# Router and experts in one block, with the first products ahead of the routing weights

### Which function is being tuned?

```python
logits = x @ router_w.T                              # (T, 64)
probs = softmax(logits)
topk_w, topk_idx = top_k(probs, 8)
topk_w = topk_w / sum(topk_w, axis=-1, keepdims=True)
combine = zeros((T, 64)).at[tok, topk_idx].add(topk_w)
for gw, uw, dw, cw in experts:                       # cw: a column of combine
    hidden = silu(x @ gw.T) * (x @ uw.T)
    acc = acc + cw[:, None] * (hidden @ dw.T)
```

### What was edited?

`route` is gone as a block of its own: its steps stand inside `experts`, so the engines pass from one part to the other through semaphores alone. The logits use two banks in place of eight. The token rows are split into high and low parts in two halves. TensorE does gate and up of the first half of slab 0 before it transposes the routing weights. The weights of slab 0 reach all rows by two products with a matrix of zeros and ones (`first_rows`); slabs from 1 on still go through memory. Two scalings of eight tiles each are now one instruction each. VectorE, not GpSimd, writes the zeros that clear the accumulators, and the clearing is done in two parts. The diff, cut to its core (of `route`, removed as a whole, nothing is shown):

```diff
         @block.sync
         def _(sp):
-            load_cw(sp, 0, 0)
+            for u in range(2):
+                load_weights(sp, io, f, u, u, first_in)
+            sp.wait_ge(moved, 2)
+            for k in range(CW_COPIES):
+                sp.dma_start(cw_rows.rearrange("(e k) t -> k e t", k=CW_COPIES)[k], cwT[:, :]).then_inc(stored, 16)
+            sp.wait_ge(stored, 16 * CW_COPIES)
             load_cw(sp, 1, 1)
...
         @block.tensor
...
-            pe.wait_ge(zeroed, 1)
-
-            for a in acc:
-                pe.matmul(a[:, :], zeros[:, :], x_hl[0][:, 0, 0:512], start=True, stop=True)
+            def clear(h):
+                for a in acc[2 * h:2 * h + 2]:
+                    pe.matmul(a[:, :], zeros[:, :], x_hl[0][:, 0, 0:512], start=True, stop=True)
+
+            for n in range(TILES):
+                for i in range(CI):
+                    ins = pe.matmul(logits[n], t.yT[:, i, n * P:(n + 1) * P], w.router[:, i, :],
+                                    start=(i == 0), stop=(i == CI - 1))
+                if n % HALF_TILES == HALF_TILES - 1:
+                    ins.then_inc(routed, 1)
+            pe.wait_ge(high_or_exp, 2)
+            pe.wait_ge(x_low, 1)
             gate_up(0, 0, True)
+            pe.wait_ge(chosen, 1)
+            for n in range(TILES):
+                ins = pe.transpose(bank[n // 4][0:EXPERTS, (n % 4) * P:(n % 4 + 1) * P], prob[:, n, :], c.ident[:, :])
+                if n % 4 == 3:
+                    ins.then_inc(turned, 1)
+            pe.wait_ge(moved, 2)
+            for h in range(2):
+                pe.matmul(bank[2 + h][:, :], first_rows[:, :], cwT[:, 512 * h:512 * h + 512], start=True, stop=True
+                          ).then_inc(turned, 1)
+            clear(0)
+            pe.wait_ge(x_low, 2)
             gate_up(1, 1, True)
+            pe.wait_ge(cw_first, 2)
+            clear(1)
             down(0, 0)
...
         def _(act):
...
+            for h in range(2):
+                act.activation(x_hl[0][:, :, 512 * h:512 * h + 512], t.yT[:, :, 512 * h:512 * h + 512], ACT.Copy, scale=XS
+                               ).then_inc(high_or_exp, 1)
+            for n in range(TILES):
+                if n % HALF_TILES == 0:
+                    act.wait_ge(neg_ready, n // HALF_TILES + 1)
+                act.activation(prob[:, n, :], logits[n], ACT.Exp, bias=neg[:, n:n + 1], accum_out=den[:, n:n + 1]
+                               ).then_inc(high_or_exp, 1)
             split_weights(0, 0, 0, True)
             split_weights(1, 1, 0, True)
+            act.wait_ge(turned, 2)
+            act.activation(cwT[:, 512:1024], bank[1][0:EXPERTS, :], ACT.Copy).then_inc(moved, 1)
+            for h in range(2):
+                act.wait_ge(turned, 2 + h + 1)
+                act.activation(cw[0][:, 512 * h:512 * h + 512], bank[2 + h][:, :], ACT.Copy).then_inc(cw_first, 1)
             for r in range(2):
                 unit(r, r, True)
...
             def unit(q, r, loads, first=False):
                 u, h = (r // 2) % 2, r % 2
-                if h == 0:
+                if first:
+                    dve.wait_ge(cw_first, h + 1)
+                elif h == 0:
                     dve.wait_ge(cw_in[u], 16 * CW_ROWS * loads)
...
+            low_rows(0)
+            dve.wait_ge(high_or_exp, 2 + TILES)
+            then(dve.reciprocal(den[:, :], den[:, :]))
+            then(dve.tensor_tensor(prob[:, :, :], prob[:, :, :], den[:, :].unsqueeze(2).broadcast_to([P, TILES, EXPERTS]), ALU.mult))
             split_weights(0, 0)
+            for n in range(TILES):
+                done.inc(dve.max(top[:, n, :], prob[:, n, :]))
...
+            then(dve.tensor_tensor(prob[:, :, :], prob[:, :, :], sum8[:, :].unsqueeze(2).broadcast_to([P, TILES, EXPERTS]), ALU.mult))
+            dve.sem_inc(chosen, 1)
+            dve.wait_ge(turned, 1)
+            dve.tensor_copy(cwT[:, 0:512], bank[0][0:EXPERTS, :]).then_inc(moved, 1)
+            low_rows(1)
             split_weights(1, 1)
             for r in range(2):
                 unit(r, r, 1, True)
```

More of the change, by code:

```diff
@@ L1680 @@
 WS, XS, HS = 64.0, 64.0, 16.0
[L1683 to L1767, removed]
@@ L1774, in load_weights, with experts @@
     sp.dma_start(f.wd[u][:, :], io["downT"][one].rearrange("o w d -> (o w) d")).then_inc(done, 16)
-def experts(nc, io, t, f, cw_rows, bank):
+def experts(nc, io, c, t, w, f, cw_rows, bank):
     acc = bank[0:4]
@@ L1804, in experts @@
         zeros = sb("zeros", [P, P], F16)
+        prob, rest = sb("r_prob", [P, TILES, EXPERTS]), sb("r_rest", [P, TILES, EXPERTS])
+        top, cwT = sb("r_top", [P, TILES, TOPK]), sb("cwT", [EXPERTS, TOK])
+        neg, den, sum8 = sb("r_neg", [P, TILES]), sb("r_den", [P, TILES]), sb("r_sum8", [P, TILES])
+        first_rows = sb("first_rows", [EXPERTS, P])
+        HALF_TILES = TILES // 2
+        logits = [bank[2 + n // HALF_TILES][:, n % HALF_TILES * EXPERTS:(n % HALF_TILES + 1) * EXPERTS] for n in range(TILES)]
+        routed, neg_ready, dve_done = sem("r_routed"), sem("r_neg_ready"), sem("r_dve_done")
+        first_in, high_or_exp, x_low, chosen = sem("r_first_in"), sem("r_high_or_exp"), sem("r_x_low"), sem("r_chosen")
+        turned, moved, stored, cw_first = sem("r_turned"), sem("r_moved"), sem("r_stored"), sem("r_cw_first")
         w_in, cw_in = [sem(f"e_w_in{u}") for u in range(2)], [sem(f"e_cw_in{u}") for u in range(2)]
-        zeroed, gated, upped, silued, weighted, hid_ready = (sem("e_zeroed"), sem("e_gated"), sem("e_upped"), sem("e_silued"),
+        gated, upped, silued, weighted, hid_ready = (sem("e_gated"), sem("e_upped"), sem("e_silued"),
                                                              sem("e_weighted"), sem("e_hid_ready"))
@@ L1833, in _ @@
             sp.wait_ge(out_sent, 16 * TILES // 2)
-        @block.gpsimd
-        def _(pool):
-            pool.memset(zeros[:, :], 0.0).then_inc(zeroed, 1)
         @block.tensor
@@ L1887, in split_weights @@
             def split_weights(e, u, loads, first):
-                if not first:
+                if first:
+                    act.wait_ge(first_in, 64)
+                else:
                     act.wait_ge(w_in[u], 32 * loads)
@@ L1954, in low, with then, low_rows @@
                 dve.tensor_tensor(hid_hl[h][1][:, :], hid[h][:, :], hid_hl[h][0][:, :], ALU.subtract).then_inc(hid_low, 1)
-            split_weights(0, 0)
+            done = Tally(dve_done)
+            def then(ins):
+                dve.wait_ge(dve_done, done.inc(ins))
+            def low_rows(h):
+                dve.wait_ge(high_or_exp, h + 1)
+                own = slice(512 * h, 512 * h + 512)
+                dve.scalar_tensor_tensor(out=x_hl[1][:, :, own], in0=t.yT[:, :, own], scalar=XS, in1=x_hl[0][:, :, own],
+                                         op0=ALU.mult, op1=ALU.subtract).then_inc(x_low, 1)
@@ new lines, in _ @@
+            done.inc(dve.memset(zeros[:, :], 0.0))
+            done.inc(dve.tensor_copy(first_rows[:, 0:EW], c.ident[0:EXPERTS, 0:1].broadcast_to([EXPERTS, EW])))
+            done.inc(dve.tensor_copy(first_rows[:, EW:P], c.ident[0:EXPERTS, 1:2].broadcast_to([EXPERTS, P - EW])))
+            for k in range(2):
+                dve.wait_ge(routed, k + 1)
+                dve.tensor_reduce(neg[:, HALF_TILES * k:HALF_TILES * (k + 1)],
+                                  bank[2 + k][:, 0:HALF_TILES * EXPERTS].rearrange("p (n e) -> p n e", n=HALF_TILES),
+                                  AX.X, ALU.max, negate=True).then_inc(neg_ready, 1)
@@ new lines, in _ @@
+            low_rows(0)
+            dve.wait_ge(high_or_exp, 2 + TILES)
+            then(dve.reciprocal(den[:, :], den[:, :]))
+            then(dve.tensor_tensor(prob[:, :, :], prob[:, :, :], den[:, :].unsqueeze(2).broadcast_to([P, TILES, EXPERTS]), ALU.mult))
+            split_weights(0, 0)
+            for n in range(TILES):
+                done.inc(dve.max(top[:, n, :], prob[:, n, :]))
+            dve.wait_ge(dve_done, done.n)
+            for n in range(TILES):
+                done.inc(dve.match_replace(rest[:, n, :], top[:, n, :], prob[:, n, :], 0.0))
@@ new lines, in _ @@
+            dve.wait_ge(dve_done, done.n)
+            done.inc(dve.tensor_tensor(prob[:, :, :], prob[:, :, :], rest[:, :, :], ALU.subtract))
+            then(dve.tensor_reduce(sum8[:, :], top[:, :, :], AX.X, ALU.add))
+            then(dve.reciprocal(sum8[:, :], sum8[:, :]))
+            then(dve.tensor_tensor(prob[:, :, :], prob[:, :, :], sum8[:, :].unsqueeze(2).broadcast_to([P, TILES, EXPERTS]), ALU.mult))
+            dve.sem_inc(chosen, 1)
+            dve.wait_ge(turned, 1)
+            dve.tensor_copy(cwT[:, 0:512], bank[0][0:EXPERTS, :]).then_inc(moved, 1)
@@ L1963, in _ @@
                     q = 4 * i + 2 * u + 2
-                    unit(q, 2 + 2 * u, i + 1 + u)
+                    unit(q, 2 + 2 * u, i + 1)
                     low(q, 0)
                     split_weights(2 * i + 2 + u, u)
```

(5 more changed lines are left out.)

### What does the profiler show before the change?

One profiled execution on the slowest core, in us unless ns is written; L12 is line 12 of the kernel. 1 busy time (PEld: TensorE's weight loads), 2 busy tenths in 40 slices (PEclk: granted clock), 3 DMA queues, 4 the chain that ended last, 5 costly groups with the idle time before them and its releaser, 6 DMA issues. The chain is left out here.

```text
span 1418.3 us, 36550 instructions
## 1 busy us (share of the span) xinstructions
PE 1259.0 (89%) x14690; PEld 868.7 (61%) x14690; DVE 950.7 (67%) x2129; ACT 666.0 (47%) x1336; POOL 174.8 (12%) x226
## 2 busy tenths in 40 slices
PE   4799999999999999999579689981489999999997
PEld 2477777777777777777445467760346566666564
DVE  8566666666666666665569577767756666666665
ACT  5466666666666566666266322111134434343443
POOL 2322222222222222210000000100000000000000
PEclk9899999999999999999789799985689999999999
DMA  5534433433444443322200000000143444434342
GB/s 171 150 95 118 118 99 87 111 105 99 116 111 102 119 109 95 96 61 46 66 1 1 1 1 1 1 1 0 28 136 111 122 116 117 118 115 126 107 129 71
DMA packets 56629, 119.65 MB, mean 84 GB/s; under 512 B 13808, under 2 KB 27376, under 8 KB 56496
## 3 DMA queue, kind: packets, MB, share of 16 engines
q1 hardware_dynamic: 56496, 117.74, 30.3%
HBM read 74.94 MB, written 1.84 MB: 54 GB/s over the span
## 5 line engine op out<-in xcount | busy, mean ns | idle before, releaser
L477 DVE TENSOR_REDUCE mx<-bank 128x1 f32<-128x384 f32 (+1 forms) x512 | 283.4, 569 | 133.3 <-PE bank L605 132.5
L605 PE MATMUL bank<-kT,qblk 96*128 96x384 f16 (+1 forms) x512 | 172.3, 339 | 15.9 <-issue 11.2
L628 PE MATMUL bank<-qblk,kT 98*128 98x128 f16 (+1 forms) x1664 | 177.6, 219 | 9.2 <-ACT weights_room L378 6.8
L289 POOL TENSOR_TENSOR ctx<-rows_room,ctx 128x384 f16<-128x384 f32 (+1 forms) x128 | 121.1, 950 | 426.7 <-DVE ctx L466 417.2
L628 PEld LDWEIGHTS bank<-qblk,kT 98*128 98x128 f16 (+1 forms) x1664 | 125.1, 99 | 59.7 <-ACT qblk L383 9.6
L1906 ACT ACTIVATE hidh<-hid 128x512 f16<-128x512 f32 x96 | 60.4, 629 | 197.9 <-DVE hid L1949 197.9
L378 ACT ACTIVATE rows_room<-bank 128x384 f32<-128x384 f32 (+1 forms) x256 | 131.4, 515 | 38.7 <-PE bank L628 38.4
L378 ACT ACTIVATE weights_room<-bank 128x384 f32<-128x384 f32 (+1 forms) x256 | 129.7, 514 | 36.6 <-PE bank L628 35.7
L591 PE MATMUL bank<-wkvh,ctx 128*128 128x256 f16 (+1 forms) x832 | 145.1, 275 | 0.0
L471 DVE SCALAR_TENSOR_TENSOR kl<-bank,bk_scaled,kh 128x384 f16<-128x384 f32 (+1 forms) x128 | 80.7, 632 | 75.4 <-ACT kh L360 74.9
L585 PE MATMUL bank<-ctx,wkvh 128*128 128x384 f16 (+1 forms) x512 | 109.9, 337 | 10.5 <-POOL ctx L289 10.2
(11 more groups left out here) (290 smaller groups left out, 2132.9 us busy)
## 6 DMA issues: line engine op xcount, KB each, us to landing
rows_room<-in_ctxT_dram SPq DMA_DIRECT2D x32, 800.5 KB, 5.1
kT<-kh SPq DMA_DIRECT2D x256, 100.1 KB, 2.6
cw<-cw_rows SPq DMA_DIRECT2D x192, 128.0 KB, 2.6
kT<-kl SPq DMA_DIRECT2D x128, 100.1 KB, 2.6
wgu<-in_guT_dram SPq DMA_DIRECT2D x48, 256.0 KB, 2.7
wd<-in_downT_dram SPq DMA_DIRECT2D x48, 128.0 KB, 2.6
q_rows<-v SPq DMA_DIRECT2D x24, 64.0 KB, 2.0
ctx<-in_x_dram SPq DMA_DIRECT2D x1, 1024.0 KB, 6.0
```

Of the source, the lines that this page charges most:

```text
L289: pool.tensor_tensor(ctx_hl[u][1][:, j, c0:c0 + w], raw[:, j, c0:c0 + w], ctx_hl[u][0][:, j, c0:c0 + w], ALU.subtract).then_inc(ctx_low, 1)
L477: dve.tensor_reduce(mx[:, h, p, n:n + 1], score[n % 2][:, 0:COLS[n][1]], AX.X, ALU.max).then_inc(mx_done, 1)
L605: pe.matmul(score[n % 2][:, 0:w], qblk[u][0:STACK, g, :, :].rearrange("p h q -> p (h q)"), kT[u][0:STACK, g, c0:c0 + w], start=True, stop= ...
L628: ins = pe.matmul(keyed[n % 2][0:rows, s * P:(s + 1) * P], kT[u][:, g, m0:m0 + rows], qblk[u][:, g, :, :].rearrange("p h q -> p (h q)"), s ...
```

### What were the times without the change?

| | before |
|---|---|
| median of three runs | 1418.53 us (1418.40 to 1418.67) |
| profiled execution, its own time | 1420.01 us |
| profiled execution, span | 1418.3 us |
| TensorE matmul busy | 1259.0 us (89%) |
| VectorE busy | 950.7 us (67%) |
| ScalarE busy | 666.0 us (47%) |

### What was predicted before the run?

The prediction took the first down product, ahead of TensorE's pauseless slab loop, to set the time: transposed weights kept at 1026.3, chain ending at 1033, 8.4 us earlier. It forecast 1410.8 us, range 1408.8 to 1414.0.

### What happened to the run time?

New time over old: 0.9947, so faster.

The changed kernel takes 1410.99 us (median of four runs, 1408.74 to 1412.58) against 1418.47 us (1417.83 to 1418.67) for the kernel before, beside it on the same chip. The ratio is 0.9947, with a 95% interval of 0.9930 to 0.9964: 7.5 us less. The profiled execution took 1412.58 us, its span 1410.9 us.

A forecast was written before the change was run, and what follows sets the result against it.

The forecast's parts named there:

- What bounds the stage: Slab loop: from 1042 us TensorE runs without a pause, so the time moves as the first down product, before at 1041.41.
- The chain from the transposed weights to the first down product: Between router and experts: spread to 1028.2, copy 0.6, table load 1.28, Silu, product, high and low parts; ends 1033, 8.4 us earlier.
- I keep 1026.3 for the transposed weights: Routing weights on VectorE: the earlier expert-weight split (some 1.1 us) and two wide products about cancel, so this moment stays 1026.3.
- just in time: First-half gate and up on TensorE: start near 1018.6, take 5.1 us, end near 1023.7, just when the transposes are wanted.
- the better of the forecast's two cases: TensorE before the first down product: full clock, spread products about 0.95 us each, second gate and up done near 1031.8; 8.4 us earlier.
- The worse case: TensorE before the first down product: clock stays at half, spreads, clearings and products last until 1037; gain 4.4 us.
- The table load on the chain: ScalarE before the first Silu: the Silu table load, 1.28 us, stands behind the copies of the spread weights.
- Everything ahead of the router: Code before the router: given no term; the change was said to act on the gap between router and experts.
- The way to the other side: Transposes and loop: pauses keep the clock at half one loop round more, giving back 8 us; 1419 us; chance of slower 0.03.

### Why was the prediction right, and where its steps missed?

**The main cause.** The kernel got 7.5 us faster (1418.47 to 1410.99 us) because the first down product, from which TensorE runs without a pause, comes 9.3 us sooner after the first logits product: 21.75 us in place of 31.08. It takes two parts of the change together: the product with zeros and ones that brings slab 0's routing weights to all rows in place of the way through memory, and the first gate and up products ahead of the transposes. With slab 0's routing weights sent through memory again, the rest from the logits on was only 2.2 us shorter than before; with the spread kept and the first gate and up products put behind the transposes, 3.8 us; with both put back, so that only the join of the two blocks and its smaller edits stayed, 0.35 us; with all of it, 9.35 us. Starting from the join, the early products alone bring 1.9 us, the spread alone 3.5 and both 9.0.

Most of what one part brings alone is not an earlier first down product but the clock. Starting from the join, the first down product moves by 0.3 us with the early products, by 0.5 with the spread and by 6.05 with both. From it to the end the kernel with the join alone takes 379.8 us, with the early products 378.2, and with the spread 376.9, as the changed kernel does. Each part alone leaves the other wait standing: without the spread VectorE waits 8.1 us for the weights from memory, and with the spread but late products it waits 8.1 us for the up product. These times are those of one trace of each kernel; the ratios of the total times (0.9947 for the change, 0.9965, 0.9975 and 1.0000 with parts put back) also put the whole change first and the join last, but with intervals of some 0.2% to either side they do not separate the parts one by one.

**What bounds the stage** was right: the prediction took TensorE's slab loop to run without a pause, so that the time moves by as much as the first down product. From the loop's first gate product to the end it is 375.6 us before and after, so between these two kernels every microsecond ahead of it counted. It does not follow for every kernel: where the clock had fallen, a first down product 3.3 us earlier left the end almost where it was.

**The chain from the transposed weights to the first down product** was right, for both kernels: predicted 6.7 us (1026.3 to 1033), measured 6.80 us (1027.22 to 1034.02), against 15.14 us before. That is 8.3 us of the gain; the prediction had 8.4. Each of its steps came within 0.1 us of its size: the spread 1.98 us, the copy 0.60, the table load 1.28, Silu 0.60, the product 0.69, the high part 0.63, the low part 0.69.

**"I keep 1026.3 for the transposed weights"**, the moment of before at which these weights are ready to be stored, missed by 1 us. The forecast was that the split of the expert weights on VectorE and the two wide scalings cancel. Counted from the first logits product the store was issued at 15.94 us before and at 14.95 us after. VectorE begins the softmax division 0.34 us earlier, since it splits only half the token rows ahead of it, and needs 0.46 us less from there to the last scaling. The transposes then took 1.30 us in place of 1.92, since the clock rose under them (0.60 from 1025 to 1026 us, 1.00 from 1026 on), but they began 0.70 us behind the end of that scaling in place of 0.12, since TensorE was still at the first gate and up products, which the forecast had done just in time; the copies behind them took 0.65 us to the store in place of 0.80, as ScalarE does one of the two. This is the term that was mis-sized: 1.0 us of gain where the forecast had none. With the 8.3 us it makes the 9.3.

**The clock** rose as the better of the forecast's two cases had it. It was at half through the first gate and up products (0.50 from 1020 to 1025 us), rose during the transposes and was at full behind them, and the spread took 1.98 us in place of 3.8. With the first gate and up products moved behind the spread, the spread did take 3.78 us. The worse case, in which the clock stays at half and the gain is 4.4 us, did not come.

**The table load on the chain** was right. With a Silu put ahead of the wait so that the table was loaded early, the first down product came 1.48 us sooner. The Trainium skill, "ScalarE: Activation LUTs", section "What ACT_TABLE_LOAD costs", counts some 1283 ns for the load and 1380 ns more for a drain; the trace agrees with the first (1.28 us), but the Silu begins 0.02 us behind the load, and no drain is seen; the measurement decides.

**Everything ahead of the router** was taken as fixed, and wasn't. In the two profiled executions the logits start 1.94 us later in the changed kernel, with the same code ahead; in the scan, from 822 to 834 us, TensorE was granted 0.50 of its clock after and 0.80 to 0.91 before. So the sum of the parts that the change touches, 9.3 us, is larger than the forecast's 8.4, and the total of 1410.99 us beside the forecast of 1410.8 agrees closer than the terms do: in these traces 0.9 us of gain that was not forecast stood against 1.9 us of delay that was not forecast either. The forecast itself was not its own sum: 8.4 us off 1418.53 is 1410.1, and the 0.7 us between was not derived. So the closeness of the total is in part luck. Whether the medians hold a like delay ahead of the router is not shown; it is shown for these two traces.

**The way to the other side**, in which the clock falls and a round of the loop runs at half, did not occur here: TensorE sat idle 1.23 us ahead of the first down product, and the clock stayed at full. It occurred in kernels where TensorE waited longer: with both parts put back it idled 4.0 us, the clock fell, and the first down product, 3.3 us earlier than before, brought only 0.35 us at the end. With zero products filling that wait the clock stayed at full and, counted from the transposes, 2.7 us came back.

### What carries over to other kernels?

Ahead of a loop that TensorE bounds, count to the first product that runs without a pause, and ask of each pair of waits whether one hides the other: here products moved into an idle stretch paid little (1.9 us, most of it by the clock) until the round trip through memory behind it was gone as well. An idle stretch of TensorE can cost twice, once itself and once in the half clock behind it: here stretches of 4.0 and 8.65 us did, one of 1.23 us did not. Independent products put into the 4.0 us, zero products here, kept the clock at full; useful ones would do work besides. A small matrix of weights that all partitions need soon came faster by a product with zeros and ones (1.8 us from the start of the product to the first use) than by a store and broadcasting loads (9.8 us from the issue of the store to the first use).

### What did the runs show of the hardware?

- The same code met the clock at another level in another execution. The 32 logits products took 3.76 us in six traces and 7.06 us, at 0.50, in a seventh, and with the same code ahead the logits began between 1009.35 and 1014.85 us. The only levels in these traces are 0.50 and 1.00; a figure between them, as 0.80, is the mean of a stretch with both. The Trainium skill, "TensorE: Matmul & The Clock Gate", section "What's actually happening", has it that the default state is throttled and activity releases it; the trace of the changed kernel agrees: the clock was at 0.50 when the first gate and up products began at 1020.20 us and, with TensorE busy meanwhile, at 1.00 from 1026 us on.
- The clock did not fall at once when the work stopped: with slab 0's weights through memory and the first products behind the transposes, it was still at 1.00 from 1035 to 1037 us, where TensorE did nothing, and at 0.50 from 1038 to 1044.
- Copies on ScalarE called for no table load of their own: with the Silu table loaded ahead (1.28 us), three copies ran, and the Silu behind them began without a further load.
